# A graph network's edge stage: another order of TensorE's work in a group, host-padded inputs, and the attribute copies on ScalarE's queue

**Trace summary.** The page is one execution under the profiler, slowest core; times in us unless marked ns, Lnnn a source line. Parts: engine busy times, 40 slices in busy tenths (PEclk is TensorE's granted clock), DMA queues, the critical chain, the costliest instruction groups (busy, mean ns, idle before and its releaser), DMA issues.

```text
span 7524.2 us, 126662 instructions
## 1 busy us (share of the span) xinstructions
PE 4261.8 (57%) x23195; PEld 3917.7 (52%) x23196; DVE 3201.7 (43%) x15355; ACT 1350.3 (18%) x4288; POOL 5186.8 (69%) x5769
## 2 busy tenths in 40 slices
PE   3655566666656666565566657999933333333334
PEld 2555555555555555555555557999723333333334
DVE  5444444444444444444444445666622222322323
ACT  2222222222222222222222223434200000000000
POOL 1777777777777777777777735666367777777774
PEclk7667766666666666677766675555555555555555
DMA  5121211111111111122111102333111111111111
GB/s 148 41 42 43 43 42 42 41 41 41 41 41 41 41 41 41 41 41 42 42 41 41 38 16 60 70 73 70 35 21 14 14 14 14 14 14 14 14 14 18
DMA packets 1112071, 290.37 MB, mean 39 GB/s; under 512 B 995470, under 2 KB 1061389, under 8 KB 1111206
## 3 DMA queue, kind: packets, MB, share of 16 engines
q1 hardware_dynamic: 957686, 93.49, 10.1%
q0 software_dynamic: 153824, 183.68, 9.2%
q10 hardware_dynamic: 336, 11.20, 0.5%
HBM read 223.34 MB, written 82.32 MB: 41 GB/s over the span
## 4 chain that ended last, share of the span: by engine, by line
PE 33%; issue 21%; DVE 20%; POOL 20%; DVEq 5%; SPq 1%; DMA 1%; ACT 0%; POOLq 0%; ACTq 0%
POOL ring L681 19%; PE bank L930 11%; PE bank L931 9%; DVE acc L1246 4%; DVE ohd_h L1228 3%; DVE small L1260 3%; DVE prod L1258 3%; PE bank L901 3%; DVEq L324 2%; PE bank L946 2%; PE bank L913 2%; PE bank L942 1%; DVEq L330 1%; DVEq L1246 1%; DVE q_row L1256 1%
## 5 line engine op out<-in xcount | busy, mean ns | idle before, releaser
L627 POOL DMA_INDIRECT records<-rec,pos x1664 | 1648.6, 991 | 771.9 <-issue 554.9
L681 POOL DMA_INDIRECT ring<-h_rows,didx x1568 | 1491.0, 951 | 593.9 <-issue 476.5
L617 POOL DMA_INDIRECT ring<-t_rows,sidx x1568 | 1522.0, 971 | 484.9 <-issue 474.4
L930 PE MATMUL bank<-ring,ident 128*128 x3328 | 1110.7, 437 | 378.9 <-issue 378.3
L1255 DVE TENSOR_TENSOR prod<-bank,q_row 128x392 f32<-128x392 f32 x416 | 235.7, 567 | 2135.8 <-PE bank L946 2135.8
L930 PEld LDWEIGHTS bank<-ring,ident 128*128 128x128 f32 x3328 | 882.8, 325 | 479.6 <-issue 479.6
L1052 PE MATMUL bank<-ring,ohd 128*128 x1664 | 376.1, 402 | 1316.7 <-DMA ring<-h_rows,didx 1316.7
L1052 PEld LDWEIGHTS bank<-ring,ohd 128*128 128x128 f32 x1664 | 362.9, 330 | 1329.5 <-issue 1329.4
L931 PE MATMUL bank<-w,cmb 113*128 113x128 f32 x3328 | 1037.2, 414 | 0.0
L901 PE MATMUL bank<-ident_h,ohd_h 128*128 128x128 bf16 x1664 | 225.4, 283 | 1337.1 <-DVE ohd_h L1228 1312.1
L1246 DVE TENSOR_TENSOR acc<-acc,bank 128x65 f32 x3328 | 732.5, 220 | 507.5 <-issue 319.5
(11 more groups left out here) (211 smaller groups left out, 6668.8 us busy)
## 6 DMA issues: line engine op xcount, KB each, us to landing
ring<-records SPq DMA_DIRECT2D x104, 536.0 KB, 4.2
rec_i<-by_d_sd SPq DMA_DIRECT2D x1664, 1.0 KB
cmb<-by_d_ea SPq DMA_DIRECT2D x1664, 8.0 KB
records<-rec,pos POOLq DMA_INDIRECT x1664, 2.2
ring<-t_rows,sidx POOLq DMA_INDIRECT x1568
ring<-h_rows,didx POOLq DMA_INDIRECT x1568, 2.3
by_d_ea<-in_ea ACTq DMA_DIRECT2D x7, 1562.5 KB, 30.2
t_rows<-cmb SPq DMA_DIRECT2D x26, 256.0 KB, 2.4
```

Of the source, the lines that this page charges most:

```text
L617: nc.gpsimd.indirect_dma_start(out=ring[:, m * W + r * U + u, :], out_offset=None, in_=t2_rows, in_offset=bass.IndirectOffsetOnAxis(ap=sid ...
L627: nc.gpsimd.indirect_dma_start(out=records, out_offset=bass.IndirectOffsetOnAxis(ap=pos[:, r, u:u + 1].bitcast(U32), axis=0), in_=rec[:, r ...
L681: nc.gpsimd.indirect_dma_start(out=h2g[:, w * W + t, :], out_offset=None, in_=h2_rows, in_offset=bass.IndirectOffsetOnAxis(ap=didx[:, k, t ...
L930: nc.tensor.matmul(p, ident[:, :], ring[:, bass.ds(at[u], 1), :].rearrange("p a c -> p (a c)"), start=True, stop=False)
```

**Old kernel.**

| what | value |
|---|---|
| median of 3 runs (7542.26 to 7556.26) | 7543.29 us |
| the profiled execution's own time | 7525.93 us |
| its span | 7524.2 us |
| busy over the span: PE, DVE, ACT, POOL | 4261.8, 3201.7, 1350.3, 5186.8 us |
| busy from 2000 to 3000 us: PE, DVE, ACT, POOL | 610.15, 433.54, 220.63, 733.59 us; granted TensorE clock 0.68 |
| PE from 2510.60 to 2521.60 us, one group | 7.36 us busy, granted clock 0.59 |
| first matmul of the pre-activations (L930) | at 184.42 us |
| transfers in GB/s, slices of 188 us | `148 41 42 43 43 42 ...` |

**Reference program.**

```python
h = relu(layernorm(x))
fwd = mlp(concat([h[dst], h[src], edge_attr]))   # 80 -> 64 -> 64
bwd = mlp(concat([h[src], h[dst], edge_attr]))
flow = segment_sum(concat([fwd, bwd]), concat([dst, src]), 12500)
x = x + mlp(flow)                                # 64 -> 64 -> 32
h = relu(layernorm(x))
x = x + segment_sum(h[dst], src, 12500)
```

**Patch.** In a group, TensorE's order was: pre-activations of r, expansion of r+1, counts of r, sums of r, transposes of r+2. It becomes: pre-activations of r, transposes of r+1, counts of r, expansion of r+1, sums of r. ScalarE's copies follow. The index pairs and the attributes come from the host already padded to the scratch tensors' length, so that the tails aren't written from SBUF, and all eight attribute copies are issued on ScalarE's queue, once x has arrived, in pieces of 1579 values in place of 125. The two stores that fill the tail of the records move from the start to the edge stage, and the record stage waits for them.

```diff
         def ea_part(c):
-            n = E // EA_PARTS
-            return tuple(t[:, c * n:(c + 1) * n].rearrange("f (a e) -> f a e", e=125) for t in (by_d_ea, ea))
+            n = EP // EA_PARTS
+            return tuple(t[:, c * n:(c + 1) * n].rearrange("f (a e) -> f a e", e=n // 16) for t in (by_d_ea, ea))
...
         def _(sp):
-            sp.wait_ge(tails_set, 1)
-            sp.dma_start(by_d_sd[0:E, :].rearrange("(p c) f -> p (c f)", p=1600),
-                         sd.rearrange("(p c) f -> p (c f)", p=1600)).then_inc(by_d_copied, 16)
-            for to, of in ((by_d_sd, tail_sd[:, :]), (records, tail_rec[:, :])):
-                sp.dma_start(to[E:EP - W * P, :], of[0:EP - W * P - E, :]).then_inc(by_d_copied, 16)
-                sp.dma_start(to[EP - W * P:EP, :].rearrange("(t p) f -> p t f", p=P), bcast_mid(of, W)).then_inc(by_d_copied, 16)
-            to, of = ea_part(0)
-            sp.dma_start(to, of).then_inc(ea_copied, 16)
-            sp.dma_start(by_d_ea[:, E:EP].rearrange("f (t c) -> f t c", c=HID),
-                         bcast_mid(tail_rec[0:EA, 0:HID], (EP - E) // HID)).then_inc(ea_copied, 16)
+            sp.dma_start(by_d_sd.rearrange("(p c) f -> p (c f)", p=EP // P), sd.rearrange("(p c) f -> p (c f)", p=EP // P)).then_inc(by_d_copied, 16)
...
-            sp.wait_ge(by_d_copied, 16 * 5)
-            sp.wait_ge(ea_copied, 16 * 2)
+            sp.wait_ge(by_d_copied, 16)
+            sp.wait_ge(ea_first, 16)
...
-            sp.wait_ge(ea_copied, 16 * (EA_PARTS + 1))
+            sp.wait_ge(ea_copied, 16 * (EA_PARTS - 1))
+            sp.dma_start(records[E:EP - W * P, :], tail_rec[0:EP - W * P - E, :]).then_inc(tail_written, 16)
+            sp.dma_start(records[EP - W * P:EP, :].rearrange("(t p) f -> p t f", p=P), bcast_mid(tail_rec[:, :], W)).then_inc(tail_written, 16)
...
         def _(act):
+            act.wait_ge(x_in, 16)
+            for c in range(EA_PARTS):
+                to, of = ea_part(c)
+                act.dma_start(to, of).then_inc(ea_first if c == 0 else ea_copied, 16)
...
-            for c in range(1, EA_PARTS):
-                to, of = ea_part(c)
-                act.dma_start(to, of).then_inc(ea_copied, 16)
...
                 for r in range(R):
                     hidden(i, r, first)
                     if r < R - 1:
+                        transposed(i, r + 1)
                         expanded(i, r + 1)
                     elif not last:
+                        transposed(i + 1, 0)
                         expanded(i + 1, 0)
-                    if r < R - 2:
-                        transposed(i, r + 2)
-                    elif not last:
-                        transposed(i + 1, r + 2 - R)
             transposed(0, 0)
             expanded(0, 0)
-            transposed(0, 1)
...
                 for r in range(R):
                     hidden(i, r, gathered)
                     if r < R - 1:
+                        transposes(i, r + 1)
+                    elif not last:
+                        transposes(i + 1, 0)
+                    counts(i, r, first)
+                    if r < R - 1:
                         expand(i, r + 1)
                     elif not last:
                         expand(i + 1, 0)
-                    counts(i, r, first)
                     sums(i, r, first)
-                    if r < R - 2:
-                        transposes(i, r + 2)
-                    elif not last:
-                        transposes(i + 1, r + 2 - R)
             pe.wait_ge(ones_set, 1)
             transposes(0, 0)
             expand(0, 0, True)
-            transposes(0, 1)
```

More of the change, by code:

```diff
@@ L139, in build @@
         ncol = sb("ncol", [NB, 1])
-        tail_sd = sb("tail_sd", [P, 2], I32)
         tail_rec = sb("tail_rec", [P, REC])
@@ L275, in build @@
         x_in, w_in, nat_in = sem("x_in"), sem("w_in"), sem("nat_in")
-        by_d_copied, ea_copied = sem("by_d_copied"), sem("ea_copied")
+        by_d_copied, ea_first, tail_written = sem("by_d_copied"), sem("ea_first"), sem("tail_written")
         tails_set = sem("tails_set")
@@ L284, in build @@
         r1_ready, r2_ready, hi_ready, mid_ready, lo_ready = sem("r1_ready"), sem("r2_ready"), sem("hi_ready"), sem("mid_ready"), sem("lo_ready")
+        ea_copied = sem("ea_copied")
         ones_set = sem("ones_set")
@@ L364, in _ @@
             sp.dma_start(xs[:, 0:NB, :], x.rearrange("p (b f) -> p b f", f=D)).then_inc(x_in, 16)
-            sp.dma_start(nat[:, :, :], sd.rearrange("(p c) k -> p c k", p=NP)).then_inc(nat_in, 16)
-            sp.dma_start(row_next[0:NP - 1, :], sd.rearrange("(p c) k -> p c k", p=NP)[1:NP, 0, :]).then_inc(nat_in, 16)
+            sp.dma_start(nat[:, :, :], sd[0:E, :].rearrange("(p c) k -> p c k", p=NP)).then_inc(nat_in, 16)
+            sp.dma_start(row_next[0:NP - 1, :], sd[0:E, :].rearrange("(p c) k -> p c k", p=NP)[1:NP, 0, :]).then_inc(nat_in, 16)
             for to, of in ((w12[:, :, :].rearrange("p u c -> p (u c)"), w12_in), (w3[:, :], w3_in), (wf2e[:, :], wf2e_in), (wn1[:, :], wn1_in),
@@ L423, in _ @@
                 sp.wait_ge(sct[r], 16 * U * NI)
+            sp.wait_ge(tail_written, 32)
             def load_records(i, first, last):
@@ L462, in rearrange_edges @@
         def rearrange_edges(pool):
-            sd_cols = sd.rearrange("(p c) k -> p c k", p=NP)
-            ea_cols = ea.rearrange("f (p c) -> p f c", p=NP)
+            sd_cols = sd[0:E, :].rearrange("(p c) k -> p c k", p=NP)
+            ea_cols = ea[:, 0:E].rearrange("f (p c) -> p f c", p=NP)
             last_at = pool.to_reg(EA * EP - 1)
@@ L559, in _ @@
             nc.gpsimd.memset(wflow[:, :, :], 0.0)
-            nc.gpsimd.memset(tail_sd[:, 0:1], 0)
-            nc.gpsimd.memset(tail_sd[:, 1:2], FAR)
             nc.gpsimd.memset(tail_rec[:, HID + 1:HID + 2].bitcast(I32), FAR)
@@ L584, in _ @@
             pool.dma_start(viol_row[:, :], viol[:, 2:3]).then_inc(viol_in, 16)
-            pool.wait_ge(by_d_copied, 16 * 5)
+            pool.wait_ge(by_d_copied, 16)
             pool.wait_ge(flag_ready, 1)
@@ L588, in _ @@
             with pool.If(unsorted_edges > 0):
-                pool.wait_ge(ea_copied, 16 * 2)
+                pool.wait_ge(ea_first, 16)
+                pool.wait_ge(ea_copied, 16 * (EA_PARTS - 1))
                 with nc.allow_non_contiguous_dma(reason="small"):
@@ L1458 @@
         wn2[k * HID:(k + 1) * HID, k, :] = w["Wn2"]
+    sd = np.zeros((EP, 2), inputs["src"].dtype)
+    sd[0:E, 0], sd[0:E, 1], sd[E:EP, 1] = inputs["src"], inputs["dst"], FAR
+    ea = np.zeros((EA, EP), np.float32)
+    ea[:, 0:E] = np.asarray(inputs["edge_attr_16"]).T
     laid = {"x": x.reshape(NB, P, D).transpose(1, 0, 2).reshape(P, NB * D),
-            "sd": np.stack([inputs["src"], inputs["dst"]], axis=1), "ea": inputs["edge_attr_16"].T,
+            "sd": sd, "ea": ea,
             "w12": w12.reshape(P, U * P), "w3": np.concatenate([as_dst, as_dst, as_dst, twice, np.concatenate([edge, edge], axis=1)], axis=0),
```

**Outcome.** New time over old: 0.9711, so faster.

After the change the kernel takes 7319.65 us (median of 8 runs, 7294.23 to 7324.79), beside 7530.68 us for the kernel before (median of 8 runs, the three of the start among them). The recorded ratio of the runs is 0.9711, with a 95% interval of 0.9694 to 0.9728 (the two medians divide to 0.972): nearly 3% faster. The forecast was 7345 us, in a range of 7290 to 7425.

What follows compares the result with a forecast made beforehand. The prediction took GpSimd, at about 10.27 us a group, to bound the gathering groups once TensorE's 3.2 us wait left. Its terms gave 7543 - 115 - 60 - 30 = 7338 us, stated as 7345, range 7290 to 7425 us.

Steps and rivals of the forecast that it cites:

- 115 us in the groups that gather: Edge stage, gathering groups: they gain only what GpSimd waits now for positions, 390 x 0.3 = 115 us.
- 60 us in the last 26 groups: End of the edge stage, groups that gather nothing: about 2.4 us gained in each, 60 us.
- 30 us at the start: Kernel start: attribute copy holding the sync queue 39.8 us goes to ScalarE's queue in long pieces, 30 us gained.
- GpSimd as the next limit: Gathering groups: GpSimd needs about 10.27 us, TensorE about 8; the rest of TensorE's gain becomes waiting for gathers.
- a way to slower: Early copies delay loads and TensorE waits over 2.5 us on ScalarE's copies: 10.8 us a group, about 7640 us; slower 0.04.

**Why the prediction was right, and where its terms were wrong.**

The time, 7319.65 us, lies in the range of 7290 to 7425, and the direction is right. The sum had three terms: 115 us in the groups that gather, 60 us in the last 26 groups, which only scatter, and 30 us at the start. The profiled executions show 110, 108 and 1 us, and 15 us lost behind the edge stage. The first term and the mechanism behind it were right. That the total came so near is in part luck: 48 us too little in one term stood against 29 too much in another and the 15 us.

**The main cause.** TensorE waited 3.2 us in each group for VectorE's destination one-hots. The transposes of the group after next stood at the end of the group, and VectorE makes their one-hots only behind the group's positions and the first of its sums. With the transposes of the next group, whose one-hots have long been made, behind the pre-activations, that wait is gone (586 us in 2000 us fell to nothing), and GpSimd, which issues eight indirect transfers a group at 1.28 us each, sets the pace. With only the order changed the kernel took 7326.07 us; with only the inputs and copies changed it took 7519.73 us, against 7530.76 before (ratio 0.9993, interval 0.9977 to 1.0009). The order is the cause, the rest brings nothing measurable.

**GpSimd as the next limit: right, and sized right.** The prediction said that gathering groups could gain only GpSimd's waiting, from 10.58 to 10.27 us, 115 us in all, and that the rest would turn into waiting for gathers. Measured: 10.28 us, 110 us, and TensorE waiting 623 us in 2000 us for gathers. (Its working has small slips: 8 x 1.28 is 10.24 us, 390 x 0.3 is 117, and only 0.22 of the 0.3 us was waiting for positions, 41.6 us in 189 groups; the other 0.1 us lay in the gaps between transfers.) Leaving out two of the four gathers of each group shows both sides. After the change a group fell to 7.78 us, the kernel to 6337.54 us. Before it a group stayed at 10.64 us and the kernel at 7562.93 us, with GpSimd idle 3.2 us a group. So the two limits lay about 0.3 us apart, and a change that frees 3.2 us of one shows 0.3 us in these groups.

**The last 26 groups: the mechanism right, the term too small.** The prediction gave them 2.4 us each, 60 us, and took TensorE's group as about 8 us: 7.4 us of work, as in one group at a clock of 0.59, and gaps. They gained 4.2 us each (10.29 to 6.14), 108 us. What was mis-sized is that work and its clock. In this stretch TensorE's work was 6.2 us a group at a clock of 0.70 before the change, and 4.8 us at 0.90 after it. Its idle time fell from 3.9 to 1.3 us: the wait of 3.2 us is gone, and one of 0.7 us for ScalarE's copy of the transposes is new. Together these are 4.0 of the 4.2 us. By the Trainium skill ("TensorE: Matmul & The Clock Gate", What's actually happening) the clock depends on how busy TensorE has been lately; this stretch agrees, with 0.90 after beside 0.70 before; the record stage, where TensorE was busy for 93% of the time at 0.50, does not. With the order alone changed it was 0.91 in these groups, so the order brings it; how it does so no run here shows.

**The start: wrong.** The prediction took 30 us for freeing the sync queue of an attribute copy that held it 39.8 us ahead of the first table store. The first pre-activation matmul moved by 0.9 us. The step that failed is that their competition with the loads would cost little beside the freed queue. Issued on ScalarE's queue at 7.9 us they kept the DMA engines busy (0.95 of their time from 8 to 20 us, beside 0.31 in the kernel before), one weight load then held the sync queue for 53.2 us in place of 16.3, and the layer norm's square root, which ScalarE runs only behind the weights' products, came at 64.1 us instead of 27.4. So the tables of pre-activations began at 72.2 us in place of 35.4 and ended at 138.7 in place of 139.5. With the copies issued only after the weights the tables began 28.5 us earlier, but the first table store took 22.2 us, and 12.3 us were left at the first pre-activation matmul. The prediction named such delayed loads only as part of a way to slower, at 7640 us; they came, and cost just the gain of the start. The Trainium skill ("DMA: Bandwidth & Descriptors", Issuing engines are not separate DMA queues) says that transfers run on the same 16 DMA engines whichever engine starts them and that issuing from several saves only sequencer time; the trace agrees with the first part, as copies issued by ScalarE held up a load of the sync queue. The page calls that time "usually small relative to the DMA itself"; here it wasn't, one issue of a 16 KB load took 53.2 us.

**The counts ahead of the expansion.** The prediction gave this step no price of its own. With the expansion put back ahead of the counts the kernel took 7357.74 us. In gathering groups TensorE then waited 1.2 us for ScalarE's copy and 0.8 us less for gathers, and the pace was 10.32 us in place of 10.28. The 26 last groups grew from 6.14 to 7.68 us, 40 us in all. Of these 1.5 us a group 0.9 are TensorE's same work at a clock of 0.75 in place of 0.90. So the transposes alone gave these groups 2.6 us each, near the 2.4 forecast, and the other 1.5 us came with the counts.

**What was given back.** In the profiled executions 15 us were lost behind the edge stage, 11 of them in the node stage, whose code the change didn't touch. The length of the node stage, from the last matmul of the record stage to the first gather of neighbours, follows the granted clock: 99.5 us in the run with the copies after the weights at 0.78, 113.1 at 0.62 (the kernel before), 124.0 at 0.50 (the kernel after). With half of the gathers left out the kernel before took 124.2 us there too, and the kernel after with the expansion put back took 113.0. So either order of work had either length, and these 11 us are not tied to the change.

**What to carry to other kernels.**

Before a wait is counted as gain, add up the busy time and fixed gaps of every other engine in the same loop: the next limit may lie 3% below, as here 10.28 us under 10.58. Then look for the stretch where that other engine has less to do, since a small stretch (here the last 26 of 416 groups, which gather nothing) can give as much as all the rest. Moving a bulk copy to another queue, or ahead, doesn't take it off the shared DMA engines; ask which small load it will now stand in front of.

**What the runs showed of the hardware.**

An indirect transfer has a steady price on GpSimd itself: 0.97 us for a gather and 0.99 us for a scatter of 128 rows, and 0.30 us between two, from 2000 to 4000 us after the change. With two gathers and four scatters in a group (half of the gathers left out) it was 0.985 and 0.997 us, so the price is one for each transfer and hardly depends on how many there are.

A busy TensorE does not always get the full clock. The record stage and the node stage of the kernel after (the stretch, its length, busy us and count of TensorE, its weight loads, VectorE, ScalarE and GpSimd, the granted clock, DMA share, GB/s):

```profile
4581.00:4781.00 200.00, 186.05 (x834) 180.00 (x834) 130.30 (x651) 80.22 (x418) 128.51 (x235) 0.50 0.35 71
...
5163.00:5260.00 97.00, 89.21 (x260) 60.15 (x260) 45.38 (x123) 24.36 (x39) 0.00 (x0) 0.50 0.00 0
```

The node stage of the kernel before, and then of the kernel with the copies after the weights:

```profile
5378.00:5465.00 87.00, 75.49 (x262) 50.71 (x262) 45.52 (x125) 23.81 (x39) 0.00 (x0) 0.62 0.00 0
```

```profile
5154.00:5240.00 86.00, 57.28 (x262) 38.12 (x262) 56.48 (x145) 23.57 (x40) 0.00 (x0) 0.78 0.01 2
```

TensorE is busy for 93% of the time in the record stage at a clock of 0.50 throughout, the lower of its two levels (1.2 GHz), and the node stage ran at 0.50, 0.62 or 0.78 with the same instructions. In the 26 last groups of the edge stage it was busy 79% of the time and had 0.90. Why the clock stays low in the one and rises in the other is open.
